# First eight projection groups side by side in eight banks, v by halves of its features, and the last chunk finished in halves

**Profile.** One profiled execution on the slowest core, in us unless ns is written; L12 is line 12 of the kernel. 1 busy time (PEld: TensorE's weight loads), 2 busy tenths in 40 slices (PEclk: granted clock), 3 DMA queues, 4 the chain that ended last, 5 costly groups with the idle time before them and its releaser, 6 DMA issues.

```text
span 1581.0 us, 23465 instructions; the slowest of 8 cores (1576.5 to 1581.0 us)
## 1 busy us (share of the span) xinstructions
PE 1549.6 (98%) x9154; PEld 726.8 (46%) x9154; DVE 429.1 (27%) x801; ACT 376.0 (24%) x581; POOL 175.8 (11%) x159
## 2 busy tenths in 40 slices
PE   5899999999999999999999999999999999999997
PEld 2344555545554554444444444444444444444443
DVE  1334434344444432122112112212112111212111
ACT  1132332323222243121112113112112112112111
POOL 2122222321211120010000000000000000000001
PEclk9999999999999999999999999999999999999999
DMA  9968776763311372511011011011012002002001
GB/s 141 174 136 161 145 143 131 151 124 94 105 55 54 101 247 94 180 67 40 1 67 41 1 60 47 1 41 67 1 40 68 0 21 87 1 8 74 0 1 54
DMA packets 38891, 119.49 MB, mean 76 GB/s; under 512 B 3840, under 2 KB 3840, under 8 KB 37760
## 3 DMA queue, kind: packets, MB, share of 16 engines
q1 hardware_dynamic: 28992, 81.81, 15.3%
q0 software_dynamic: 9792, 36.18, 14.7%
HBM read 120.59 MB, written 48.23 MB: 107 GB/s over the span
## 4 chain that ended last, share of the span: by engine, by line
PE 96%; DMA 3%; POOL 1%; ACT 0%; issue 0%; DVE 0%; POOLq 0%; DVEq 0%; ACTq 0%
PE ps L334 21%; PE ps L207 21%; PE ps L221 21%; PE ps L174 13%; PE ps L185 7%; PE ps L293 7%; DMA wv_bf<-wv 3%; PE ps L243 1%; PE ps L257 1%; PE ps L264 1%; PE ps L304 1%; PE ps L313 1%; PE ps L282 1%; POOL wqk_bf L595 0%; ACT sqs L525 0%
## 5 line engine op out<-in xcount | busy, mean ns | idle before, releaser
L221 PE MATMUL ps<-x_fm,wgu 128*128 128x512 bf16 x1536 | 362.9, 379 | 1.0 <-DVE h_fm L396 1.0
L207 PE MATMUL ps<-x_fm,wgu 128*128 128x512 bf16 x1536 | 362.9, 379 | 0.0
L334 PE MATMUL ps<-wd_bf,h_fm 128*128 128x512 bf16 x1536 | 332.8, 379 | 0.0
L396 DVE TENSOR_TENSOR h_fm<-silu_s,ps 128x512 bf16<-128x512 bf16 x192 | 132.1, 688 | 500.6 <-PE ps L221 467.0
L174 PE MATMUL ps<-x_fm,wqk_bf 128*128 128x512 bf16 x1024 | 242.8, 383 | 16.7 <-DMA wqk_bf<-wqk 16.6
L334 PEld LDWEIGHTS ps<-wd_bf,h_fm 128*128 128x128 bf16 x1536 | 150.3, 98 | 181.2
L207 PEld LDWEIGHTS ps<-x_fm,wgu 128*128 128x128 bf16 x1536 | 149.8, 98 | 180.2
L221 PEld LDWEIGHTS ps<-x_fm,wgu 128*128 128x128 bf16 x1536 | 149.6, 98 | 180.1 <-issue 1.4
L512 ACT ACTIVATE silu_s<-ps 128x512 bf16<-128x512 f32 x192 | 114.6, 597 | 480.2 <-PE ps L207 480.0
L525 ACT ACTIVATE sqs<-h1f 128x1024 bf16<-128x1024 f32 x64 | 67.5, 1054 | 375.0 <-DVE h1f L432 297.1
L174 PEld LDWEIGHTS ps<-x_fm,wqk_bf 128*128 128x128 bf16 x1024 | 94.0, 98 | 122.0 <-issue 20.6
(11 more groups left out here) (52 smaller groups left out, 557.7 us busy)
## 6 DMA issues: line engine op xcount, KB each, us to landing
xr<-x SPq DMA_DIRECT2D x32, 512.0 KB, 3.9
out<-h1f SPq DMA_DIRECT2D x32, 512.0 KB, 2.6
x_fm<-xT POOLq DMA_DIRECT2D x8, 1024.0 KB, 11.8
x1t_scr<-x_tm SPq DMA_DIRECT2D x32, 256.0 KB, 2.4
x1f_scr<-x1f SPq DMA_DIRECT2D x32, 256.0 KB, 3.2
wgu_scr<-wgu POOLq DMA_DIRECT2D x16, 512.0 KB, 8.6
x_fm<-x1f_scr SPq DMA_DIRECT2D x8, 1024.0 KB, 6.0
wgu<-wgu_scr SPq DMA_DIRECT2D x4, 2048.0 KB, 13.9
```

The lines of the kernel that those rows point to most:

```text
L207: ins = e.matmul(ps[:, b, :], pairs[hc // 4][:, 0, kc, (hc % 4) * P:(hc % 4 + 1) * P], x1_fm[:, f % 2, :, kc, :], start=(kc == 0), stop=(k ...
L221: ins = e.matmul(ps[:, b, :], pairs[hc // 4][:, 1, kc, (hc % 4) * P:(hc % 4 + 1) * P], x1_fm[:, f % 2, :, kc, :], start=(kc == 0), stop=(k ...
L334: ins = e.matmul(ps[:, b + n2, :], h_fm[:, hc, cc * P:(cc + 1) * P], wd[:, hc, n2 * 512:(n2 + 1) * 512], start=(hc == 0), stop=(hc == H3C ...
L396: e.tensor_tensor(h_fm[:, hc, :], silu_s[:, n % 2, :], ps[:, gu_bank(f, hc) + 1, :], ALU.mult).then_inc(sem["h"], 1)
```

**Starting point.**

| before | value |
| --- | --- |
| time, median of 3 runs (lowest, highest) | 1583.89 us (1582.6, 1584.71) |
| profiled execution: its time, its span on the slowest core | 1582.62 us, 1581.0 us |
| TensorE busy | 1549.6 us, 98% of the span |
| first matmul starts, after a wait for wqk | 16.59 us |
| waits of v's projection for wv, two in all | 4.9 us, the longest 3.8 us |
| granted TensorE clock at 45 to 50, 50 to 55, 55 to 60, 60 to 65 us | 1.00, 0.80, 0.52, 1.00 |
| mean share of the DMA engines at 20 to 60 us, by 5 us | 1.01 to 1.06 |
| other waits of TensorE that the view of waits lists | 1.0 us |
| last matmuls end, end of the span | 1572.3 us, 1581.0 us |

**Task.**

```python
qkv = x @ Wqkv_w.T + Wqkv_b                     # q, k, v: 16 heads x 64
scores = einsum('bhld,bhmd->bhlm', q, k / 8)
y = einsum('bhlm,bhmd->bhld', scores * causal, v)
x1 = layernorm(x + y @ out_w.T + out_b)
h = silu(x1 @ (w_gate / 127).T) * (x1 @ (w_up / 127).T)
out = layernorm(x1 + h @ (w_down / 127).T)
```

**Patch.** For tile 0, x is loaded in four pieces of two feature blocks each, and the weights of the first four k and the first four q groups in four pieces that match them. As each pair of pieces lands, TensorE adds its part to all eight groups, one in each PSUM bank. The other eight k and q groups have their weights in four pieces behind these. v's groups now run over the four chunks with the first half of the features, and then with the second, in every tile. For the last chunk of the kernel the down projection finishes one half of the features ahead of the other; residual, sum and square are taken by halves, and the two halves are normalised by GpSimd and VectorE and stored by two queues. In the chunk loop VectorE's reciprocal moves behind the evacuation of the sixth group.

```diff
@@ TensorE
-                    s, n2 = (idx - 16) // 2, idx % 2
+                    n2, s = (idx - 16) // 4, idx % 4
+                    if T == 0 and s == 0:
+                        e.wait_ge(sem["wv%d" % n2], 16)
...
+            def first_projections():
+                for st in range(4):
+                    e.wait_ge(sem["xs%d" % st], 16)
+                    e.wait_ge(sem["wqa%d" % st], 16)
+                    for j in range(8):
+                        for kc in (2 * st, 2 * st + 1):
+                            ins = e.matmul(ps[:, j, :], wqa[:, kc, j, :], x_fm[:, 0, kc, :],
+                                           start=(kc == 0), stop=(kc == DC - 1))
+                        if st == 3:
+                            ins.then_inc(sem["proj"], 1)
...
-                e.wait_ge(sem["vev"], 8 * T + 2 * c + 2)
+                e.wait_ge(sem["vev"], 8 * T + c + 5)
...
+                if n == 2 * CHUNKS - 1:
+                    for n2 in range(2):
+                        for hc in range(H3C):
+                            ins = e.matmul(ps[:, b + n2, :], h_fm[:, hc, cc * P:(cc + 1) * P],
+                                           wd[:, hc, n2 * 512:(n2 + 1) * 512],
+                                           start=(hc == 0), stop=(hc == H3C - 1))
+                        ins.then_inc(sem["dn"], 1)
+                    return
...
-            for idx in range(24):
+            first_projections()
+            for idx in range(8, 24):
                 projection(0, idx)
@@ VectorE
+            def last_residual(half):
...
+                c = slice(half * 512, (half + 1) * 512)
+                e.scalar_tensor_tensor(h1f[:, n % 3, c], ps[:, dn_bank(TILES - 1, 3) + half, :], SQ * SQ, x1_in[:, 3, c],
+                                       ALU.mult, ALU.add, accum_out=st[:, 2 * half:2 * half + 1]).then_inc(sem["res"], 1)
...
+                e.tensor_scalar(h1f[:, n % 3, 512:], h1f[:, n % 3, 512:], st[:, 3:4], st[:, 7:8],
+                                ALU.add, ALU.mult).then_inc(sem["last"], 1)
...
+                fill(G, 5)
                 reciprocal(G)
-                fill(G, 5)
@@ ScalarE
+            for half in range(2):
+                e.wait_ge(sem["res"], n + 1 + half)
+                e.activation(sqs[:, half * 512:(half + 1) * 512], h1f[:, n % 3, half * 512:(half + 1) * 512],
+                             AF.Square, scale=1.0 / 32.0,
+                             accum_out=st[:, 1 + 4 * half:2 + 4 * half]).then_inc(sem["sq"], 1)
...
+            e.dma_start(out=out_h[(CHUNKS - 1) * P:, 512:], in_=h1f[:, n % 3, 512:]).then_inc(sem["last"], 16)
@@ GpSimd
-            load_x_fm(0)
-            load_wqk(4)
-            load_wqk(0)
-            load_wqk(5)
+            for st in range(4):
+                e.dma_start(out=x_fm[:, 0, 2 * st:2 * st + 2, :], in_=xT_h[0][:, 2 * st:2 * st + 2, :],
+                            max_dma_last_dim=8192).then_inc(sem["xs%d" % st], 16)
+                e.dma_start(out=wqa[:, 2 * st:2 * st + 2, :, :], in_=wqa_h[st],
+                            max_dma_last_dim=8192).then_inc(sem["wqa%d" % st], 16)
...
-            for i in (1, 6, 2, 7, 3):
-                load_wqk(i)
+            for j in range(4):
+                e.dma_start(out=wqb[:, j, :, :], in_=wqb_h[j],
+                            max_dma_last_dim=8192).then_inc(sem["wqb%d" % j], 16)
```

More of the change, by code:

```diff
@@ L33 @@
     "const", "cols", "vb", "ob", "wo0", "wo1", "xf0", "xf1", "xr0", "xr1", "tm0", "tm1", "fm0", "fm1",
-    "wqk0", "wqk1", "wqk2", "wqk3", "wqk4", "wqk5", "wqk6", "wqk7", "wv0", "wv1",
+    "xs0", "xs1", "xs2", "xs3", "wqa0", "wqa1", "wqa2", "wqa3", "wqb0", "wqb1", "wqb2", "wqb3", "wv0", "wv1",
     "cv2", "cv3", "cv4", "cv5", "cvd",
@@ L40 @@
     "op", "xob", "res", "sq", "mean", "var", "sqrt", "rstd", "ln", "x1T", "x1ev",
-    "g", "u", "silu", "h", "dn",
+    "g", "u", "silu", "h", "dn", "last",
 )
@@ L74, in build_core_program @@
     xT_h = nc.dram_tensor("xT", [TILES, P, DC, 512], F32, kind="ExternalInput").ap()
-    wqk_h = nc.dram_tensor("wqk", [8, P, DC * 256], F32, kind="ExternalInput").ap()
+    wqa_h = nc.dram_tensor("wqa", [4, P, 2048], F32, kind="ExternalInput").ap()
+    wqb_h = nc.dram_tensor("wqb", [4, P, DC * 256], F32, kind="ExternalInput").ap()
     wv_h = nc.dram_tensor("wv", [2, P, DC * 512], F32, kind="ExternalInput").ap()
@@ L101, in at @@
         return put(name, shape, dtype, o), o
-    wqk, base = at("wqk_bf", [P, 8, DC, 256], BF16)
+    wqa, base = at("wqa_bf", [P, DC, 8, P], BF16)
+    wqb, _ = at("wqb_bf", [P, 4, DC, 256], BF16)
     wv, _ = at("wv_bf", [P, 2, DC, 512], BF16)
@@ L162, in projection @@
                 if idx == 0:
-                    e.wait_ge(sem["xf%d" % (T % 2)], 16 * (T // 2 + 1))
+                    e.wait_ge(sem["xf%d" % (T % 2)], 16 * ((T + 1) // 2))
                 if T > 0 and idx < 2:
@@ L167, in projection @@
                     i = idx // 2
-                    oc = i if b else 8 + i
-                    if idx >= 2:
+                    j = 2 * (i // 2) - 4 + b
+                    if T == 0 and i == 4:
+                        e.wait_ge(sem["qev" if b else "kev"], 1)
+                    elif idx >= 2:
                         e.wait_ge(sem["qev" if b else "kev"], 8 * T + i)
                     if T == 0 and i % 2 == 0:
-                        e.wait_ge(sem["wqk%d" % (oc // 2)], 16)
+                        e.wait_ge(sem["wqb%d" % j], 16)
                     for kc in range(DC):
-                        ins = e.matmul(ps[:, b, :], wqk[:, oc // 2, kc, (oc % 2) * P:(oc % 2 + 1) * P],
+                        w = wqa[:, kc, idx, :] if i < 4 else wqb[:, j, kc, (i % 2) * P:(i % 2 + 1) * P]
+                        ins = e.matmul(ps[:, b, :], w,
                                        x_fm[:, T % 2, kc, :], start=(kc == 0), stop=(kc == DC - 1))
                 else:
-                    s, n2 = (idx - 16) // 2, idx % 2
+                    n2, s = (idx - 16) // 4, idx % 4
+                    if T == 0 and s == 0:
+                        e.wait_ge(sem["wv%d" % n2], 16)
                     if idx < 18:
                         e.wait_ge(sem["qev" if b else "kev"], 8 * T + 8)
-                        if T == 0:
-                            e.wait_ge(sem["wv%d" % n2], 16)
                     else:
@@ L382, in q_evacuation @@
                 e.wait_ge(sem["proj"], 24 * T + 2 * i + 2)
-                e.tensor_scalar(qk[T % 2][:, i, :], ps[:, 1, :], 1.0, cols[:, i:i + 1],
+                e.tensor_scalar(qk[T % 2][:, i, :], ps[:, 2 * i + 1 if T == 0 and i < 4 else 1, :], 1.0, cols[:, i:i + 1],
                                 ALU.mult, ALU.add).then_inc(sem["qev"], 1)
@@ L387, in v_evacuation @@
                 e.wait_ge(sem["proj"], 24 * T + 16 + j + 1)
-                s, n2 = j // 2, j % 2
-                e.tensor_tensor(v[T % 2][:, s, n2 * 512:(n2 + 1) * 512], ps[:, n2, :],
+                n2, s = j // 4, j % 4
+                e.tensor_tensor(v[T % 2][:, s, n2 * 512:(n2 + 1) * 512], ps[:, j % 2, :],
                                 vb_bc[:, n2 * 512:(n2 + 1) * 512], ALU.add).then_inc(sem["vev"], 1)
@@ L434, in residual2, with last_moments @@
                                        accum_out=stats[:, n % 3, 0:1]).then_inc(sem["res"], 1)
+            def last_residual(half):
+                n = 2 * CHUNKS - 1
+                st = stats[:, n % 3, :]
+                e.wait_ge(sem["dn"], 4 * TILES + half)
+                if half == 0:
+                    e.wait_ge(sem["lt3"], 16 * TILES)
+                    e.wait_ge(sem["out%d" % (n % 3)], 16 * ((n - CHUNKS) // 3))
+                c = slice(half * 512, (half + 1) * 512)
+                e.scalar_tensor_tensor(h1f[:, n % 3, c], ps[:, dn_bank(TILES - 1, 3) + half, :], SQ * SQ, x1_in[:, 3, c],
+                                       ALU.mult, ALU.add, accum_out=st[:, 2 * half:2 * half + 1]).then_inc(sem["res"], 1)
+            def last_moments():
+                n = 2 * CHUNKS - 1
+                st = stats[:, n % 3, :]
+                m = 2 * n
+                e.wait_ge(sem["res"], n + 1)
+                e.wait_ge(sem["sq"], n + 1)
+                e.tensor_scalar(st[:, 4:5], st[:, 0:1], 1.0 / D, None, ALU.mult).then_inc(sem["mean"], 1)
+                e.tensor_scalar(st[:, 6:7], st[:, 1:2], EPS, None, ALU.add).then_inc(sem["mean"], 1)
+                last_residual(1)
+                e.wait_ge(sem["res"], n + 2)
+                e.wait_ge(sem["mean"], m + 2)
+                e.scalar_tensor_tensor(st[:, 4:5], st[:, 2:3], 1.0 / D, st[:, 4:5],
+                                       ALU.mult, ALU.add).then_inc(sem["mean"], 1)
+                e.wait_ge(sem["mean"], m + 3)
+                e.tensor_scalar_mul(st[:, 3:4], st[:, 4:5], -1.0).then_inc(sem["mean"], 1)
+                e.wait_ge(sem["mean"], m + 4)
+                e.scalar_tensor_tensor(st[:, 6:7], st[:, 4:5], st[:, 3:4], st[:, 6:7],
+                                       ALU.mult, ALU.add).then_inc(sem["var"], 1)
```

(54 more changed lines are left out.)

**Forecast.** TensorE, busy for 98% of the span, was taken as the bound, so only start gaps and the tail could yield: 1.6 us from the tail plus 0.4 from the start, 1583.9 - 2.0 = 1581.9 us, range 1578.6 to 1584.6.

**Outcome.** Change in run time: -0.16%.

| | before | after |
| --- | --- | --- |
| time, median of the 20 runs of each, side by side | 1582.67 us | 1580.24 us |
| ratio, 95% interval | | 0.9984 (0.9977 to 0.9992) |
| profiled execution: span of the slowest core | 1581.0 us | 1579.2 us |
| the same, mean of the eight cores | 1578.97 us | 1577.09 us |

The account below looks back on a forecast made before the run.

Parts of the forecast that it names:

- The gain at the start is given back at the next arrival: First chunk's output projection: moved up 6.4 us, it waits some 4 us for wo's second half; 1.8 us remain.
- The early first groups turn into later waits: Start, tile 0: bytes ahead of wv are unchanged, so the first eight groups' early start mostly becomes waits; v begins near 48.5.
- What is left of the start: Start of the kernel: net gain between +1.8 and -0.8 us, taken as 0.4.
- The lower bound: Start of the kernel: -0.8 us, if matmuls behind the new pause for wo are slow and 2.6 us goes again.
- The strongest way to slower: Start: smaller transfers delay wo by 2 us and slow matmuls return, 2.8 lost against the tail's 1.6, for 1585.1 us.
- The change only reorders groups that never wait: Tile loops between start and tail: no time to gain there, as the reordered groups never wait.
- The tail: Behind the last matmul: residual, square and normalisation, halved, give about 1.7 us, less some small steps: 1.6.

**Why the time came out as forecast, and one step did not.**

The main cause of the 2.4 us is not at the start, where most of the change is. It is the last chunk in halves, 1.43 us from the last matmul to the end of the span (8.73 to 7.30 us with that part alone), and the place of one reciprocal of VectorE, 1.13 us (1458.41 to 1457.28 us from the start of the third chunk's output projection to the last matmul with that swap alone, 1457.27 in the whole change). The start (the early first groups and v by halves) showed no gain: alone it took 1582.7 us against 1582.0, ratio 1.0006 (0.9996 to 1.0015).

- **The gain at the start is given back at the next arrival: right.** The prediction said that v would lose its pause for the second half of its weights, and that the output projection of the first chunk, moved up by some 6 us, would wait about 4 us for the second half of wo (that projection's weights), which lands no earlier. It started at 74.31 us, waited 3.34 us for a half that landed near 79.4, and the eight matmuls behind ran in 3.57 us instead of 1.89, at a granted clock of 0.50. With that wait alone taken out (the first chunk's projection used the first half of wo twice), the kernel took 1575.7 us instead of 1580.1, and the third chunk's output projection began 5.7 us earlier on the mean core of the profiled execution. That shows where v's gain went.
- **The early first groups turn into later waits: right.** With only these eight groups added, TensorE started 5.1 us earlier as a mean over the cores, yet v started at 46.8 us where it had at 46.7; over the cores it waited 6.0 us for v's weights as a mean, before 5.1, and on the slowest core 3.3 us more between its first pieces; the kernel took 1583.2 us against 1582.0.
- **What is left of the start, taken as a gain of 0.4 us out of +1.8 to -0.8: the size was off.** The start alone cost 0.7 us, inside its uncertainty. The lower bound stood for the case that the matmuls behind the new pause are slow. On the slowest core after the change they were: the first eight lost 1.68 us (3.57 against 1.89) and the next 16 lost 1.25 (4.87 against 3.62), 2.9 in all where 2.6 was counted. So on that core the lower bound came about, not the middle. The prediction also did its sum on one core, while the time is that of the slowest of eight. With the start alone the mean core took 0.5 us less (1578.40 against 1578.91), near the 0.4, and the slowest 0.7 more (1581.14 against 1580.46). The wider spread goes with the early first groups: the slowest core is 1.6 us behind the mean before, 1.8 with v by halves alone, 2.3 with the first eight groups alone, 2.5 in the whole change. Why they spread the cores is open, and the change without them was not run.
- **The strongest way to slower, 1585.1 us by later weights of the output projection and slow matmuls (it lay outside the stated range): only its second half came.** The second half of wo landed at 78.4 us as a mean over the cores, before at 78.1.
- **"The change only reorders groups that never wait" in the loops between: wrong.** One group did wait, 1.0 us at 620.3 us, and the profile before listed that wait. The swap of the reciprocal and the sixth evacuation lets VectorE free the bank before ScalarE has loaded its table and taken the square root; worth 1.13 us, and left out of the sum. For the order of v in the later tiles the step held: with the start alone, which has that order, the middle stayed at 1458.43 us.
- **The tail, 1.6 us: right in kind, and measured 1.43.** The halved residual (1.23 to 0.69) and square (1.06 to 0.63) gave 0.97 of the 1.15 us that their halves make. GpSimd's normalisation gave 0.15 of 0.6: 1.04 us for half the features instead of 1.19 for all. Part of the variance's arithmetic now runs beside the square; from the end of the square to the normalisation 1.03 us pass instead of 1.24, which made up for some of that.

The total came out near the forecast of 2.0 us by luck: a term that was missing (1.13) and one that was counted too high at the start (0.4 for a loss of 0.7) nearly cancelled. Of the 1.7 us between the forecast time, 1581.9, and the measured 1580.24, 1.2 lie in the starting value, 1583.9 from three runs where 20 gave 1582.67. By the three parts: 1.43 and 1.13 less, and 0.7 more with its wide interval, 1.9 against the measured 2.4 (1.3 to 3.6 by the ratio's interval). What remains of the difference is inside the uncertainty of the start, and stays open.

**What to carry to other kernels.**

When a stage waits for a stream of transfers whose bytes do not change, removing one wait moves TensorE up to the next arrival in the same queue: look up when that lands before counting the gain, and count the slow matmuls behind a pause in both places. A short wait in a list of waits, even one of 1 us in 1580, is worth tracing to the instruction that ends it: here a swap of two lines brought nearly as much as a tail rewritten in halves. And when several cores run one program, forecast the slowest: a change that helps the mean core and spreads the cores can cost time, as the start alone did here by the two means (0.5 us less on the mean core, 0.7 more on the slowest), though the interval of the time still includes no change.

**What the runs showed of the hardware that was not expected.**

- The length of a pause alone did not tell whether the matmuls behind it were slow. With the start alone, core 3 paused 2.17 us for the second half of the output projection's weights and its next eight matmuls took 3.17 us, at a granted clock of 0.66 over 75 to 80 us; with the whole change, core 1 paused 3.42 us at the same place and took 1.89, at 1.00. What else decides it, these runs do not show.
- Half of the last normalisation on GpSimd took 1.04 us beside VectorE's half (0.55, started 0.06 earlier), where all of it alone had taken 1.19. The Trainium skill, "SBUF — State Buffer", section "SBUF: two separate sides", says that VectorE and GpSimd share a pair of ports, which an instruction of GpSimd, or one of VectorE in some of its modes, holds to its end while the other waits. 1.04 is near 0.49, the rest of VectorE's instruction, plus about half of 1.19, which would fit. A part of GpSimd's time that does not shrink with the features would fit as well; no run here had GpSimd do its half alone, and no trace shows in which mode VectorE's instruction ran, so it is not shown.
